# GpSimd waits for a block's landing ahead of the next block's first gather, in place of fills between the gathers of a block

## The chip, the cores and the metric

One core of a Trainium2 chip runs the whole program. The metric is the device time of one execution in microseconds; before the change it was 941.61 us, the median of three runs (941.57 to 942.03).

## The reference

Two transformer-like layers on 2048 tokens of width 128. The part that matters here is the first layer's sparse attention: every query attends to its 64 latest keys and to 32 more that an index score selects.

```python
s_i = relu(einsum('bthd,bsd->bths', q_i, k_i))
I = einsum('bths,h->bts', s_i, idx_w)          # index score of every query and key
I = where(local, inf, I); I = where(causal, -inf, I)
_, idx = top_k(I, 96)                          # 64 local keys and 32 selected ones
key_c = (c_kv @ W_uk)[bi, idx]; value = (c_kv @ W_uv)[bi, idx]
kr_sel = (x @ W_kr)[bi, idx]
...
scores = (einsum(query_c, key_c) + einsum(query_r, key_r)) * scale
out = einsum(softmax(scores), value) @ W_out
# then: layer norm, a routed feed-forward of 32 experts, and a second layer of its own
```

## The kernel before

The 2048 queries are cut into 16 tiles of 128, and a tile into 8 blocks of 16 queries. A block needs 16 x 32 selected key rows; GpSimd fetches them with four indirect DMAs of 128 rows each ("gathers") from `key_rows` in HBM into one slot of a ring of 28 slots (21 in `G`, 3 in `xT`, 4 in `w_first`). Tiles 1 to 4 (`ONE_HOT`) select by matmul instead and use no gather, and four blocks of tile 0 have fixed rows, so that 92 blocks of 128 are gathered. GpSimd waits for the selection of a tile (`idx_ready`), and from the 29th slot on for the block that last used the slot (`pv`); then it runs ahead of VectorE, which waits for a block's four gathers (`s_g`) and rotates its keys, and TensorE then transposes them. Between the gathers of one block GpSimd fills a small tile (`spacer`) and waits until the fill is done; between two blocks there is no fill. After tiles 6 to 15 it also scatters one tile's rows to `xslots`.

Of the kernel before, what the change touches and what calls it, by code (L numbers as in the profile page):

```python
# [30 lines left out]
P = 128  # L31
# [13 lines left out]
GPB = 4  # L45
# [18 lines left out]
RING = RING_G + RING_X + RING_W  # L64
NVS, NOH = 7, 6
LAG_S, LAG_M, LAG_E, LAG_R, LAG_N, LAG_T, LAG_W = 1, 2, 3, 4, 5, 6, 7
LAG_SCATTER = 6
SPACE = 64
FIXED = LW // QB
WARM_TILE, WARM_K, WARM_P, WARM_T = 10, 2, 1, 0  # L70
SHIFTS = (0, -32, -16, -4, -1, 1, 4, 16, 32)
# [24 lines left out]
def ring_order(n):  # L96

    return sum(1 for m in range(n) if m // NB not in ONE_HOT)


def gathered(o):

    return 64 * (o // RING + (1 if o % RING >= FIXED else 0))
# [166 lines left out]
def program(nc, dram, out):  # L270
    with ExitStack() as ctx:
        def sb(name, shape, dt=F32):
            return ctx.enter_context(nc.sbuf_tensor(name, shape, dt))

        def sem(name):
            return ctx.enter_context(nc.semaphore(name))
# [15 lines left out]
        rot = sb("rot", [P, 6, NT, HALF])  # L292
        rtmp = sb("rtmp", [P, 2, NT, HALF])
        rank_tab = sb("rank_tab", [P, 2, 2, HALF])
        spacer = sb("spacer", [P, SPACE])
        raw = sb("raw", [P, HALF + 1])
        dlt = sb("dlt", [P, 8, HALF + 1])
        xT = sb("xT", [P, L])
# [117 lines left out]
        s_g = [sem(f"s_g{i}") for i in range(RING)]  # L416
# [10 lines left out]
        def rotary_angles(eng, link, tmp, tables):  # L427

            cd = dlt[:, 6:7, 0:HALF].to_broadcast([P, NT, HALF])
            sd = dlt[:, 7:8, 0:HALF].to_broadcast([P, NT, HALF])  # L430
            for k in tables:
                c, sn = tab[:, 2 * k, :, :], tab[:, 2 * k + 1, :, :]
                for dst, a, b, op in ((2 * k, c, sn, ALU.subtract), (2 * k + 1, sn, c, ALU.add)):
                    link(eng.tensor_tensor(tmp[:, 0, :, :], a, cd, ALU.mult))
                    link(eng.tensor_tensor(tmp[:, 1, :, :], b, sd, ALU.mult))
                    link(eng.tensor_tensor(rot[:, dst, :, :], tmp[:, 0, :, :], tmp[:, 1, :, :], op))
# [4 lines left out]
        def scatter(pool, t):  # L441

            pool.wait_ge(s["slots_ready"], t + 1)
            pool.wait_ge(s["x1d"], t + 1)
            pool.indirect_dma_start(
                xslots, bass.IndirectOffsetOnAxis(ap=slot_in[:, t:t + 1], axis=0), xr[:, t, :], None,
                bounds_check=NSLOT - 1, oob_is_err=False).then_inc(s_sct[t % 4], 16)
# [36 lines left out]
        with nc.Block() as block:  # L484
# [98 lines left out]
            @block.gpsimd  # L583
            def _(pool):
                pool.memset(zrow[:, :], 0.0).then_inc(s["zeroed"], 1)
                pool.memset(ohsum[:, :], 0.0).then_inc(s["zeroed"], 1)
                pool.memset(klocT[:, 0:PAD], 0.0).then_inc(s["zeroed"], 1)
                pool.memset(PR[:, :, NS:], 0.0).then_inc(s["zeroed"], 1)
                pool.memset(lrow[:, :, 0:2 * DR], 0.0).then_inc(s["zeroed"], 1)

                done = [0]

                def link(ins):
                    done[0] += 1
                    ins.then_inc(s["rope_p"], 1)
                    pool.wait_ge(s["rope_p"], done[0])

                pool.wait_ge(s["rope"], 6)
                pool.wait_ge(s["ld_tab"], 16)
                rotary_angles(pool, link, QF[:, 0:4, :].rearrange("p a (b f) -> p (a b) f", f=HALF).rearrange(  # L600
                    "p (a t) f -> p a t f", a=2), (2, 0))
                pool.wait_ge(s["kr_out"], 16)
                for t in range(NT):
                    if t not in ONE_HOT:
                        pool.wait_ge(s["idx_ready"], t + 1)
                        for g in range(FIXED * GPB if t == 0 else 0, NG):
                            o = ring_order(NB * t + g // GPB)
                            if g % GPB == 0 and o == ring_clear:
                                pool.wait_ge(s["lT"], NT)
                                pool.wait_ge(s["val_out"], 32)  # L610
                                pool.wait_ge(s["kb"], 7)
                            if g % GPB == 0 and o == RING_G:
                                pool.wait_ge(s["kproj"], 4 * CHUNKS)
                                pool.wait_ge(s["kv_mm"], 2)
                            if g % GPB == 0 and o == RING - RING_W:
                                pool.wait_ge(s["w_cp"], 3)
                            if g % GPB == 0 and o >= RING:
                                pool.wait_ge(s["pv"], ring_block[o - RING] + 1)
                            if g % GPB:
                                link(pool.memset(spacer[:, :], 0.0))  # L620
                            pool.indirect_dma_start(  # L621
                                ring[o % RING][:, g % GPB, DR:], None, key_rows,
                                bass.IndirectOffsetOnAxis(ap=idx[:, t, g:g + 1], axis=0),
                            ).then_inc(s_g[o % RING], 16)
                    if t == LAG_SCATTER:
                        pool.wait_ge(s["zslots"], 64)
                    if t >= LAG_SCATTER:
                        scatter(pool, t - LAG_SCATTER)
                for t in range(NT - LAG_SCATTER, NT):
                    scatter(pool, t)  # L630
                second_gpsimd(pool)
# [1601 lines left out]
```

## Time and profile before

| | before |
|---|---|
| time, median of 3 | 941.61 us |
| the profiled execution's own time | 943.45 us |
| its span | 941.4 us |
| PE busy | 843.0 us (90%) |
| DVE busy | 679.5 us (72%) |
| ACT busy | 508.6 us (54%) |
| POOL busy | 492.9 us (52%) |
| POOL's share of the chain that ended last | 18% |
| mean granted TensorE clock | 0.899 |

The busy shares are averages over stages that differ. The chain that ended last is followed back from the last instruction, from each piece of work to what released it. PE is TensorE, DVE is VectorE, ACT is ScalarE and POOL is GpSimd; a POOL gather's busy time is the time in which GpSimd prepares and issues it, and the rows land later.

### The profile page before, as it was taken

How to read it: one execution, taken by the hardware profiler on the slowest of the kernel's cores; microseconds unless marked ns; L12 is line 12 of the kernel's file. 1: busy time of each engine (PE TensorE's matmuls, PEld its weight loads, DVE VectorE, ACT ScalarE, POOL GpSimd, SP SyncE). 2: the span in 40 equal slices, each digit the busy share in tenths (PEclk: the TensorE clock that was granted, in tenths of full speed). 3: DMA queues.
4: the chain of work that ended last, by engine and by line, in shares of the span. 5: the costliest groups of instructions: out<-in, count | busy, mean ns of one | idle time of the engine just before them, and what ended most of it. 6: DMA issues, size and time to landing. Idle time of an engine off the chain costs nothing.

```text
span 941.4 us, 17728 instructions
## 1 busy us (share of the span) xinstructions
PE 843.0 (90%) x5742; PEld 492.5 (52%) x5742; DVE 679.5 (72%) x1979; ACT 508.6 (54%) x1463; POOL 492.9 (52%) x738
## 2 busy tenths in 40 slices
PE   6879899999999999999999979968889986979784
PEld 3335456565555565656565645545559432535352
DVE  2879799888698898999899976412222389586863
ACT  5546656654468778877877744434432243334130
POOL 4610038887857777777777777777300524211200
PEclk8758999999999999999999985767698998979797
DMA  8300122122101111111111111091025100000000
GB/s 256 62 21 1 30 48 56 46 57 49 33 20 25 29 24 26 29 23 29 28 29 24 29 27 26 23 253 24 21 86 157 50 9 0 1 12 0 12 11 12
DMA packets 59642, 39.98 MB, mean 42 GB/s; under 512 B 27072, under 2 KB 51360, under 8 KB 59424
## 3 DMA queue, kind: packets, MB, share of 16 engines
q1 hardware_dynamic: 44064, 23.40, 9.7%
q0 software_dynamic: 12800, 14.15, 6.6%
q10 hardware_dynamic: 2688, 1.31, 0.5%
q8 instruction: 47, 0.77, 0.3%
q14 instruction: 43, 0.35, 0.1%
HBM read 33.31 MB, written 5.55 MB: 41 GB/s over the span
## 4 chain that ended last, share of the span: by engine, by line
PE 48%; POOL 18%; DVE 12%; issue 11%; ACT 6%; DMA 3%; SPq 0%; DVEq 0%; POOLq 0%; ACTq 0%
POOL G L621 12%; PE psK L745 6%; PE psI L655 5%; PE psS L1753 3%; PE psP L807 3%; PE psK L641 3%; ACT R L903 2%; POOL spacer L620 2%; PE psP L814 2%; PE psP L796 2%; PE psS L781 2%; DVE G L1971 2%; POOL w_first L621 2%; PE psS L784 2%; DVE SC L1115 1%
## 5 line engine op out<-in xcount | busy, mean ns | idle before, releaser
L621 POOL DMA_INDIRECT G<-key_rows,idx x284 | 284.9, 1003 | 184.7 <-DVEq L1142 85.6
L655 PE MATMUL psI<-kiT,qiT 64*128 64x512 f32 (+5 forms) x320 | 91.9, 597 | 18.0 <-ACT R L903 17.6
L999 ACT ACTIVATE PR<-PR,rinv 128x208 f32<-128x208 f32 x128 | 58.8, 459 | 74.3 <-DVE rinv L1319 74.2
L641 PE MATMUL psK<-cst 128*128 128x512 bf16 x315 | 95.8, 416 | 0.0
L1031 ACT ACTIVATE PT<-psP 128x256 f32<-128x256 f32 x128 | 48.4, 378 | 85.8 <-PE psP L814 83.7
L1115 DVE SCALAR_TENSOR_TENSOR SC<-R,w_i,SC 128x512 f32<-128x512 f32 (+5 forms) x120 | 78.4, 653 | 5.4 <-ACT R L903 2.5
L1145 DVE MAX8 top<-SC 128x8 f32<-128x128 f32 (+15 forms) x64 | 78.5, 1226 | 2.3
L903 ACT ACTIVATE R<-psI 128x512 f32<-128x512 f32 (+5 forms) x160 | 73.3, 510 | 11.6 <-PE psI L655 9.9
L1147 DVE FIND_INDEX8 idxf<-top,SC 128x8 uint32<-128x128 f32 (+15 forms) x64 | 78.2, 1222 | 0.0
L1259 DVE TENSOR_TENSOR G<-G,rank_tab 128x256 f32<-128x256 f32 x75 | 31.0, 414 | 58.9 <-DMA G<-key_rows,idx 58.7
L1548 POOL TENSOR_SCALAR rstd<-mv 128x4 f32<-128x4 f32 x12 | 3.1, 258 | 129.3 <-DVE mv L1944 129.3
L1007 ACT ACTIVATE KT<-psK 96x512 f32<-96x512 f32 x96 | 56.8, 591 | 22.1 <-PE psK L733 21.4
L733 PE MATMUL psK<-cst,G 128*96 128x128 f32 x300 | 49.8, 293 | 14.9 <-DVE G L1259 14.9
L784 PE MATMUL psS<-klocT,Q 64*128 64x80 f32 x256 | 60.0, 316 | 0.0
L745 PE MATMUL psK<-tab,kmu 128*96 128x512 bf16 x192 | 58.3, 386 | 0.8 <-DVE KT L1281 0.7
L993 ACT ACTIVATE PR<-S,nmin 128x208 f32<-128x208 f32 x128 | 58.6, 458 | 0.0
L1149 DVE MATCH_REPLACE8 SC<-top,SC 128x128 f32<-128x128 f32 (+15 forms) x48 | 58.2, 1213 | 0.0
L781 PE MATMUL psS<-KT,Q 96*32 96x128 f32 x1024 | 56.9, 296 | 0.6
L621 POOL DMA_INDIRECT w_first<-key_rows,idx x48 | 49.1, 1022 | 15.9 <-POOL spacer L620 12.3
L733 PEld LDWEIGHTS psK<-cst,G 128*96 128x96 f32 x300 | 37.2, 135 | 36.6 <-DVE G L1259 22.7
L807 PE MATMUL psP<-PT,V 80*32 80x128 f32 x256 | 55.8, 303 | 0.2 <-ACT ot_region L1040 0.2
L1311 DVE CUSTOM_DVE_ANT_0 S<-psS,cst 128x208 f32<-128x208 f32 x128 | 46.9, 366 | 11.5 <-PE psS L784 11.5
(348 smaller groups left out, 1897.7 us busy)
## 6 DMA issues: line engine op xcount, KB each, us to landing
G<-key_rows,idx POOLq DMA_INDIRECT x284, 2.4
rtmp<-idx_rows SPq DMA_DIRECT2D x32, 128.0 KB
xslots<-zrow SPq DMA_DIRECT2D x4, 320.0 KB, 9.1
SC<-xslots SPq DMA_DIRECT2D x8, 160.0 KB
yslots<-SC ACTq DMA_DIRECT2D x8, 160.0 KB, 2.6
V<-val_rows SPq DMA_DIRECT2D x15, 80.0 KB
xr<-in_x SPq DMA_DIRECT2D x1, 1024.0 KB, 9.5
qiT<-in_w_gate SPq DMA_DIRECT2D x4, 256.0 KB, 4.3
```

The costliest lines, as they stand in the source:

```text
L621: pool.indirect_dma_start(ring[o % RING][:, g % GPB, DR:], None, key_rows, bass.IndirectOffsetOnAxis(ap=idx[:, t, g:g + 1], axis=0),).then ...
L641: pe.matmul(ps[:, :].rearrange("p (a n) -> p a n", a=2), warm_w, warm_x, start=True, stop=True, skip_group_check=True)
L655: pe.matmul(psI[i][:, 0:w], lhs, kiT[64 * i:64 * i + 64, CH * c:CH * c + w], start=True, stop=True).then_inc(s["i_mm"], 1)
L733: mm = pe.transpose(psK[0:KW, P * j:P * (j + 1)], ring[ring_order(n) % RING][:, j, :], ident)
L745: mm = pe.matmul(psK[0:KW, :], key_part[part][:, kt, :], one_hot[o % NOH], start=(kt == 0 and part == 0), stop=(kt == kts - 1 and part == ...
L781: pe.matmul(ps[32 * j:32 * j + 32, 0:P], qb[0:KW, 32 * j:32 * j + 32], KT[0:KW, n % 2, j, :], start=True, stop=True, skip_group_check=True)
L784: pe.matmul(ps[:, P:NS], qb[2 * DR:, :], klocT[2 * DR:, w0:w0 + WIN], start=True, stop=True, skip_group_check=True).then_inc(s["s_mm"], 1)
L807: pe.matmul(o, V[:, t % 2, b, :], PT[0:WIN, n % 2, P:2 * P], start=True, stop=False, skip_group_check=True)
L903: act.activation(R[:, (m // 2) % 2, 2 * pair + i, 0:w], psI[i][:, 0:w], ACT.Relu).then_inc(s["i_relu"], 1)
L1115: dve.scalar_tensor_tensor(out=dst, in0=R[:, m % 2, h, 0:w], scalar=w_i[:, h:h + 1], in1=dst, op0=ALU.mult, op1=ALU.add).then_inc(s["comb" ...
L1145: ins = dve.max(out=top[:, r, :], in_=a)
L1147: ins = dve.max_index(out=idxf[:, 8 * r:8 * r + 8], in_max=top[:, r, :], in_values=a)
```

## The change

The fill between the gathers of a block goes, with its tile. Ahead of a block's first gather GpSimd now waits until all four gathers of the gathered block before it have landed.

```diff
-SPACE = 64
...
-        spacer = sb("spacer", [P, SPACE])
...
                             if g % GPB == 0 and o >= RING:
                                 pool.wait_ge(s["pv"], ring_block[o - RING] + 1)
-                            if g % GPB:
-                                link(pool.memset(spacer[:, :], 0.0))
+                            if g % GPB == 0 and o > FIXED:
+                                pool.wait_ge(s_g[(o - 1) % RING], gathered(o - 1))
                             pool.indirect_dma_start(
                                 ring[o % RING][:, g % GPB, DR:], None, key_rows,
                                 bass.IndirectOffsetOnAxis(ap=idx[:, t, g:g + 1], axis=0),
                             ).then_inc(s_g[o % RING], 16)
```

`gathered(o)` is the count that the slot's semaphore has when block `o` has landed: 64 for each use of the slot, 16 from each gather.

## Rows read from the trace of the kernel before

**Rows 1.** The gather's line L621: ns min/median/max and start us; landing from issue.

```profile
L621 POOL DMA_INDIRECT G<-key_rows,idx x284: 942/952/1910, 29.2 to 663.7; - x142
...
DMA to landing us min/median/max: 2.2/2.4/6.3
```

**Rows 2.** Timeline of GpSimd: start us, duration us, instruction, [idle before <-releaser].

```profile
129.95 0.95 POOL L621 DMA_INDIRECT G<-key_rows,idx  x1 [78.07 <-DVEq L1142]
...
170.14 0.94 POOL L621 DMA_INDIRECT G<-key_rows,idx  x1 [0.30 <-issue]
...
218.40 0.17 POOL L620 MEMSET spacer<- 128x64 f32 x1
218.83 0.95 POOL L621 DMA_INDIRECT xT<-key_rows,idx  x1 [0.27 <-POOL spacer L620]
...
277.73 0.97 POOL L621 DMA_INDIRECT G<-key_rows,idx  x1 [7.56 <-DVEq L1142]
```

**Rows 3.** Timeline of VectorE: its rotation of the last gathered block.

```profile
666.11 0.42 DVE L1259 TENSOR_TENSOR G<-G,rank_tab 128x256 f32<-128x256 f32 x1 [4.98 <-DMA G<-key_rows,idx]
```

## The prediction

> GpSimd's gather stream sets the end of the attention stage. From tile 8's first gather at 277.73 us it issues nearly without a break, and VectorE waited 4.98 us for the last block's landing before it rotated it at 666.11 us [rows 2, 3]. What delays that landing delays everything behind it, one for one.
>
> Before, a block takes four gathers of 0.95 us, three fills with their gaps (0.17 + 0.27 us), and 0.30 us of plain issue between two gathers: 5.4 us at best [rows 1, 2]. From 277.73 to 666.11 us the 64 blocks of tiles 8 to 15 took about 5.9 us each, with seven scatters of some 1.3 us taken off.
>
> After, the fills go, which saves about 0.14 us at each of three places, since two gathers with nothing between them still stand 1.25 us apart [rows 2]. But the stream stops after every block: the last gather lands 2.4 us after its start [rows 1], so a block takes 3 x 1.25 + 2.4 + up to 0.3 us to start again, 6.15 to 6.45 us, and a little more where gathers run long. I take 6.4. The scatters hide in the landing wait.
>
> The sum: tiles 5 to 7 (24 blocks from 129.95 us) end at about 284 us, past the 277.73 us at which tile 8's selection is there [rows 2]; 64 blocks more end at about 693 us instead of 666. The kernel grows by 27 us, to 968 us. Slack ahead of the early tiles absorbs nothing of this, because the stream itself ends last.
>
> The strongest way to not slower: back-to-back gathers stand closer than 1.25 us, land in the 2.2 us of the minimum, and lose none of the half microsecond by which blocks now exceed their 5.4 us; a block then takes about 5.8 us and the time is about 937 us.
>
> I predict 968 us, with a range of 948 to 994 us; faster by over 0.2%: 0.10, within 0.2%: 0.04, slower by over 0.2%: 0.86.

## The result and the profile after

The kernel became slower by nearly a tenth.

| | before | after |
|---|---|---|
| time, median of 10 runs | 942.29 us | 1032.56 us |
| lowest and highest | 939.26 to 943.54 us | 1025.78 to 1036.92 us |
| ratio after/before, 95% interval | | 1.0957, [1.0928, 1.0985] |
| the profiled execution's own time | 943.45 us | 1033.31 us |
| its span | 941.4 us | 1031.3 us |
| PE busy | 843.0 us (90%) | 880.6 us (85%) |
| DVE busy | 679.5 us (72%) | 680.4 us (66%) |
| ACT busy | 508.6 us (54%) | 509.9 us (49%) |
| POOL busy | 492.9 us (52%) | 441.5 us (43%) |
| DMA's share of the chain that ended last | 3% | 12% |
| mean granted TensorE clock | 0.899 | 0.856 |

GpSimd does less work and the kernel takes longer: what grew is its idle time. The gather's line answers to [rows 1]; it is L619 now. The columns are ns min/median/max and the first and last start in us, then who ended GpSimd's idle time before it (us, times), and the landing from issue.

```profile
L619 POOL DMA_INDIRECT G<-key_rows,idx x284: 942/947/1865, 29.6 to 758.5; - x142
...
  DMA G<-key_rows,idx: 140.2, 63
...
  DMA w_first<-key_rows,idx: 18.3, 9
  DMA xT<-key_rows,idx: 18.1, 9
...
DMA to landing us min/median/max: 2.3/2.4/5.9
```

One gather costs what it did (947 ns in the median, 952 before) and lands as soon as it did (2.4 us in the median). New are the 81 waits that the profile puts down to a landing of selected rows, 177 us together; before there was none.

GpSimd's timeline after, answering to [rows 2] (start us, duration us, instruction, [idle before <-releaser]): the first block of tile 5, the first gather of tile 8, and a late block, each block with the next one's first gather.

```profile
127.96 0.95 POOL L619 DMA_INDIRECT G<-key_rows,idx  x1 [72.49 <-DVEq L1140]
129.21 0.95 POOL L619 DMA_INDIRECT G<-key_rows,idx  x1 [0.30 <-issue]
130.47 0.95 POOL L619 DMA_INDIRECT G<-key_rows,idx  x1 [0.31 <-issue]
131.72 0.95 POOL L619 DMA_INDIRECT G<-key_rows,idx  x1 [0.30 <-issue]
134.34 0.95 POOL L619 DMA_INDIRECT G<-key_rows,idx  x1 [1.67 <-DMA G<-key_rows,idx]
...
300.64 0.97 POOL L619 DMA_INDIRECT G<-key_rows,idx  x1 [0.64 <-issue]
...
734.16 0.95 POOL L619 DMA_INDIRECT G<-key_rows,idx  x1 [2.22 <-DMA G<-key_rows,idx]
735.42 0.95 POOL L619 DMA_INDIRECT G<-key_rows,idx  x1 [0.30 <-issue]
736.67 0.95 POOL L619 DMA_INDIRECT G<-key_rows,idx  x1 [0.30 <-issue]
737.92 0.94 POOL L619 DMA_INDIRECT G<-key_rows,idx  x1 [0.30 <-issue]
741.03 0.95 POOL L619 DMA_INDIRECT G<-key_rows,idx  x1 [2.16 <-DMA G<-key_rows,idx]
```

VectorE's timeline after, answering to [rows 3]: the rotation of that late block, and the last one.

```profile
740.31 0.43 DVE L1257 TENSOR_TENSOR G<-G,rank_tab 128x256 f32<-128x256 f32 x1 [4.99 <-DMA G<-key_rows,idx]
...
760.88 0.43 DVE L1257 TENSOR_TENSOR G<-G,rank_tab 128x256 f32<-128x256 f32 x1 [6.03 <-DMA G<-key_rows,idx]
```

Two things are read here. The last landing moved from 666.11 to 760.88 us, by 94.8 us, and what follows it takes 270.4 us (1031.3 - 760.88) against 275.3 before: the loss lies ahead of the last landing, all of it. And a block now has two parts: from its first gather to its fourth, 3.76 us; and from the fourth to the next block's first, called its tail here. The tail of the first block shown is 2.62 us, that of the late one 3.11: VectorE starts on the landed rows 2.39 us after the last gather's start, and GpSimd only 0.72 us behind it (741.03 - 740.31).

Worked out from the starts of all gathers of tiles 8 to 15: from first to fourth 3.86 us on average, tail 3.34 us (median 3.12); before, 4.60 and 1.45 us.

### The profile page after: what moved, and what is told of

Read it like the earlier page. It is cut to its first block, busy times and chain, and to the rows that moved or that the text cites. A ratio compares the mean times of both kernels' runs of the same rounds, so it can differ in the third digit from the quotient of the medians.

```text
span 1031.3 us, 17515 instructions
## 1 busy us (share of the span) xinstructions
PE 880.6 (85%) x5742; PEld 502.7 (49%) x5742; DVE 680.4 (66%) x1979; ACT 509.9 (49%) x1463; POOL 441.5 (43%) x462
## 4 chain that ended last, share of the span: by engine, by line
PE 46%; POOL 13%; DMA 12%; issue 11%; DVE 10%; ACT 6%; SPq 0%; POOLq 0%; DVEq 0%; ACTq 0%
POOL G L619 8%; DMA G<-key_rows,idx 8%; PE psK L743 6%; PE psI L653 5%; PE psS L1751 3%; PE psP L805 3%; PE psK L639 2%; ACT R L901 2%; PE psP L812 2%; PE psP L794 2%; PE psS L779 2%; POOL w_first L619 2%; PE psS L782 2%; POOL xT L619 2%; DVE G L1969 1%
## 5 line engine op out<-in xcount | busy, mean ns | idle before, releaser
L619 POOL DMA_INDIRECT G<-key_rows,idx x284 | 281.6, 991 | 294.5 <-DMA G<-key_rows,idx 135.5
L653 PE MATMUL psI<-kiT,qiT 64*128 64x512 f32 (+5 forms) x320 | 96.1, 621 | 24.4 <-ACT R L901 24.3
L639 PE MATMUL psK<-cst 128*128 128x512 bf16 x315 | 101.1, 435 | 5.5 <-ACT KT L1005 5.5
L731 PE MATMUL psK<-cst,G 128*96 128x128 f32 x300 | 56.0, 319 | 44.2 <-DVE G L1257 44.0
L731 PEld LDWEIGHTS psK<-cst,G 128*96 128x96 f32 x300 | 39.4, 146 | 75.2 <-DVE G L1257 63.2
L782 PE MATMUL psS<-klocT,Q 64*128 64x80 f32 x256 | 63.8, 334 | 0.0
L619 POOL DMA_INDIRECT w_first<-key_rows,idx x48 | 47.0, 980 | 34.1 <-DMA w_first<-key_rows,idx 13.8
L779 PE MATMUL psS<-KT,Q 96*32 96x128 f32 x1024 | 60.5, 313 | 0.6
L805 PE MATMUL psP<-PT,V 80*32 80x128 f32 x256 | 59.0, 318 | 0.2 <-ACT ot_region L1038 0.2
L794 PE MATMUL psP<-cst,PR 128*128 128x128 f32 x256 | 57.8, 313 | 0.1
```

Of the source, the lines that this page charges most:

```text
L619: pool.indirect_dma_start(ring[o % RING][:, g % GPB, DR:], None, key_rows, bass.IndirectOffsetOnAxis(ap=idx[:, t, g:g + 1], axis=0),).then ...
L639: pe.matmul(ps[:, :].rearrange("p (a n) -> p a n", a=2), warm_w, warm_x, start=True, stop=True, skip_group_check=True)
L653: pe.matmul(psI[i][:, 0:w], lhs, kiT[64 * i:64 * i + 64, CH * c:CH * c + w], start=True, stop=True).then_inc(s["i_mm"], 1)
L731: mm = pe.transpose(psK[0:KW, P * j:P * (j + 1)], ring[ring_order(n) % RING][:, j, :], ident)
L779: pe.matmul(ps[32 * j:32 * j + 32, 0:P], qb[0:KW, 32 * j:32 * j + 32], KT[0:KW, n % 2, j, :], start=True, stop=True, skip_group_check=True)
L782: pe.matmul(ps[:, P:NS], qb[2 * DR:, :], klocT[2 * DR:, w0:w0 + WIN], start=True, stop=True, skip_group_check=True).then_inc(s["s_mm"], 1)
```

## The experiments

The four kernels differ in what GpSimd does around its gathers, and in nothing else; each edit is shown against the changed kernel. They shared seven runs of the kernel before on the same chip, 942.28 us (941.23 to 945.91). The theory, "serial landing", is that the wait puts the landing of a block's last gather, and GpSimd's restart behind it, into every block. Its rival, "unpaced gathers", is that gathers without fills between them land late, and that the wait only shows it.

### Neither fills nor the wait

```diff
-                            if g % GPB == 0 and o > FIXED:
-                                pool.wait_ge(s_g[(o - 1) % RING], gathered(o - 1))
```

> Neither the fills nor the landing wait: gathers of all blocks follow each other. Theory 'serial landing' (the wait puts the last gather's landing and GpSimd's restart, some 3.1 us, into every block): a block falls from 7.2 us to 4 x 1.25 us plus what gathers run long, about 5.3 us, less than the 5.9 us of before, and the last landing comes at 620 to 645 us instead of 666 us, where TensorE's own pace of about 4.2 us a block begins to bind: 900 to 925 us. Rival 'unpaced gathers' (without fills the gathers of a block land late, and the wait only shows it): landings past 2.4 us also here, and a time near the changed kernel's 1032 us, above 1000 us.

Measured: 901.07 us, ratio to before 0.9558 [0.9531, 0.9585]. VectorE's timeline has its last rotation here:

```profile
622.86 0.42 DVE L1255 TENSOR_TENSOR G<-G,rank_tab 128x256 f32<-128x256 f32 x1 [4.13 <-DMA G<-key_rows,idx]
```

GpSimd's timeline shows the gathers 1.25 us apart across the border of a block as well (the gather at 436.16 is a block's first); the scatter at 446.39 stands between two tiles:

```profile
434.91 0.94 POOL L617 DMA_INDIRECT G<-key_rows,idx  x1 [0.30 <-issue]
436.16 0.95 POOL L617 DMA_INDIRECT G<-key_rows,idx  x1 [0.30 <-issue]
...
445.14 0.94 POOL L617 DMA_INDIRECT G<-key_rows,idx  x1 [0.30 <-issue]
446.39 1.02 POOL L443 DMA_INDIRECT xslots<-xr,slot_in  x1 [0.30 <-issue]
447.71 0.97 POOL L617 DMA_INDIRECT G<-key_rows,idx  x1 [0.30 <-issue]
```

The median landing was 2.5 us, against 2.4, and none took more than 4.1. Unpaced gathers land nearly as before, and leaving out the fills alone gains 41 us. The rival falls, and the wait by itself costs 131.5 us (1032.56 - 901.07).

The expectation thought that TensorE's pace would begin to bind. What the rows show is that GpSimd waited for a tile's selection, longest ahead of tile 8:

```profile
275.65 0.97 POOL L617 DMA_INDIRECT G<-key_rows,idx  x1 [15.74 <-DVEq L1138]
```

So tile 8 began hardly earlier than before (275.65 us, before 277.73), and the gain lies behind it: 5.43 us a block in tiles 8 to 15, against 6.07.

### The fills put back, the wait kept

```diff
+                            if g % GPB:
+                                link(pool.memset(spacer[:, :], 0.0))
```

The fill's tile comes back with it.

> The fills put back, the landing wait kept. 'Serial landing': three fills cost some 0.14 us each and the tail of 3.1 us stays, so a block takes 7.6 us and the time is about 1032 + 88 x 0.42 = 1069 us (1055 to 1080). 'Unpaced gathers': with the fills back the landing is prompt again, and the time falls below 1000 us.

Measured: 1088.87 us, ratio 1.1531 [1.1462, 1.16]: the other way from the rival's, and 20 us beyond the theory's. The tail stayed (3.27 us on average in tiles 8 to 15), but with fills the way from first to fourth gather took 4.52 us against 3.86, 0.66 us and not 0.42. Its timeline shows where: the gap behind a fill is 0.27 us, but 0.51 to 0.56 us once or twice in each block of tiles 8 to 15.

```profile
709.05 0.94 POOL L623 DMA_INDIRECT w_first<-key_rows,idx  x1 [2.33 <-DMA w_first<-key_rows,idx]
710.00 0.17 POOL L622 MEMSET spacer<- 128x64 f32 x1
710.67 0.95 POOL L623 DMA_INDIRECT w_first<-key_rows,idx  x1 [0.51 <-POOL spacer L622]
711.63 0.17 POOL L622 MEMSET spacer<- 128x64 f32 x1
712.34 0.94 POOL L623 DMA_INDIRECT w_first<-key_rows,idx  x1 [0.55 <-POOL spacer L622]
713.28 0.17 POOL L622 MEMSET spacer<- 128x64 f32 x1
713.72 0.95 POOL L623 DMA_INDIRECT w_first<-key_rows,idx  x1 [0.27 <-POOL spacer L622]
```

These long gaps are no work of the landing wait. The kernel before has them too, 70 among the 192 fills of tiles 8 to 15 and none in tiles 5 to 7, at the very same gathers of the same blocks:

```profile
369.55 0.95 POOL L621 DMA_INDIRECT G<-key_rows,idx  x1 [0.27 <-POOL spacer L620]
370.50 0.17 POOL L620 MEMSET spacer<- 128x64 f32 x1
371.22 0.95 POOL L621 DMA_INDIRECT G<-key_rows,idx  x1 [0.56 <-POOL spacer L620]
```

What makes them no run shows.

### The wait set one block further back

```diff
-                            if g % GPB == 0 and o > FIXED:
-                                pool.wait_ge(s_g[(o - 1) % RING], gathered(o - 1))
+                            if g % GPB == 0 and o > FIXED + 1:
+                                pool.wait_ge(s_g[(o - 2) % RING], gathered(o - 2))
```

> No fills; GpSimd waits for the landing of the block before the last one instead of the last one, so the wait instruction stays but what it waits for landed some 3 us before. 'Serial landing': a block takes 5.3 to 5.7 us and the time is 900 to 945 us, near the kernel with neither. Rival 'the wait as an instruction' (a further wait in front of a gather costs some half a microsecond even when it is met): a block of 5.8 us or more, above 945 us.

Measured: 896.87 us, ratio 0.9523 [0.949, 0.9556], slightly below the forecast's lower end. The wait is still there, and the timeline shows that a block's first gather, behind it, stands the plain 0.30 us off that any two gathers do (434.73 - 433.48 = 1.25 us):

```profile
433.48 0.94 POOL L619 DMA_INDIRECT G<-key_rows,idx  x1 [0.30 <-issue]
434.73 0.94 POOL L619 DMA_INDIRECT G<-key_rows,idx  x1 [0.30 <-issue]
435.97 0.94 POOL L619 DMA_INDIRECT G<-key_rows,idx  x1 [0.30 <-issue]
```

So it is at 61 of the 64 first gathers of tiles 8 to 15; two of the others waited for a tile's selection, and one for a late landing, 1.60 us.

A wait for something already landed is nearly free; what costs is to wait for the gather just issued. This kernel and the one with neither differ by 4 us, and their runs just overlap (895.45 to 900.35 and 899.88 to 902.55, four runs each). The gather stream has no part in that: the last block's rotation stands at 622.45 us here and at 622.86 there, and what follows it took 271.0 and 275.6 us.

```profile
622.45 0.42 DVE L1257 TENSOR_TENSOR G<-G,rank_tab 128x256 f32<-128x256 f32 x1 [4.15 <-DMA G<-key_rows,idx]
```

### The other wait moved off the landing wait

From the 29th slot on two waits stand in front of a block's first gather: for the slot's last reader, and behind it for the landing. Here the first is made one gather earlier.

```diff
-                            if g % GPB == 0 and o >= RING:
-                                pool.wait_ge(s["pv"], ring_block[o - RING] + 1)
+                            if g % GPB == GPB - 1 and RING <= o + 1 < len(ring_block):
+                                pool.wait_ge(s["pv"], ring_block[o + 1 - RING] + 1)
```

> The landing wait as changed, but the wait for the ring slot's last reader (pv) is moved from in front of a block's first gather to in front of the fourth gather of the block before, so that the landing wait stands alone. In the changed kernel's trace a block's last gather to the next block's first is about 2.6 us up to the 28th slot, where only the landing is waited for, and 3.1 us from the 29th on, where both waits stand there. If the second wait after the landing makes that half microsecond: 3.1 falls to 2.6 us in 68 blocks, and the time falls by about 34 us to 998 us (990 to 1010). If it is the landing itself that is later in that stage: no change, 1025 to 1037 us.

Measured: 1013.91 us, ratio 1.0754 [1.0701, 1.0807]: 18.7 us below the changed kernel, about half of what was expected and clear of no change. The median tail of tiles 8 to 15 fell from 3.12 to 2.71 us. GpSimd and VectorE in a late block:

```profile
729.68 0.94 POOL L619 DMA_INDIRECT G<-key_rows,idx  x1 [0.30 <-issue]
732.29 1.01 POOL L619 DMA_INDIRECT G<-key_rows,idx  x1 [1.67 <-DMA G<-key_rows,idx]
```

```profile
732.06 0.42 DVE L1257 TENSOR_TENSOR G<-G,rank_tab 128x256 f32<-128x256 f32 x1 [5.63 <-DMA G<-key_rows,idx]
...
738.55 0.43 DVE L1257 TENSOR_TENSOR G<-G,rank_tab 128x256 f32<-128x256 f32 x1 [5.70 <-DMA G<-key_rows,idx]
```

The landing still takes 2.38 us (732.06 - 729.68), and GpSimd now follows it by 0.23 us instead of 0.72. The same holds in all blocks in which VectorE was waiting already, so that its start marks the landing: 0.71 to 0.75 us in 46 of 46 in the changed kernel; here 0.23 to 0.24 in 36, and 0.72 to 0.73 in five. Those five end a tile, where a scatter follows and the wait for the next tile's selection stands in front of the same gather. So the further wait lengthened the restart by half a microsecond, though it was long met: the slot of the changed kernel's gather at 741.03 us was last rotated at 544.46 us. The last landing came 22.3 us earlier (738.55 against 760.88). The expected 34 us were half a microsecond in all of 68 blocks; in tiles 8 to 15 a block fell by 0.37 us in the mean (7.19 to 6.82), as tile borders kept the half microsecond and the way to the fourth gather grew by 0.04; and what follows the last landing took 274.9 us, against 270.4. Why a wait that is met costs this beside one that is pending, the trace doesn't show.

## Why the prediction had the direction right and the size wrong

The main cause of the measured 90 us is the wait for the block just issued: it turns the landing of every block's last gather into time in which GpSimd issues nothing. With the wait alone taken out, and no fills either, the kernel took 901.07 us instead of 1032.56; with the wait kept but aimed at the block before the last one, 896.87 us. The prediction had this mechanism. It made the cost of a block's end too small, 2.65 us from the fourth gather's start to the next block's first gather, called the tail here; measured were 3.34 us in tiles 8 to 15.

- **That the gather stream sets the end of the attention stage: right.** The last block's rotation moved by 94.8 us (666.11 to 760.88 us), and the span by 89.9 us (941.4 to 1031.3).
- **That leaving out the fills saves about 0.14 us at three places of a block: right in a quiet block, too little over the stage.** In tiles 8 to 15 the way from a block's first to its fourth gather took 4.60 us on average before, and 3.85 without fills and without the wait: 0.75 us, not 0.42. Of the 192 gaps behind a fill there, 70 were 0.52 to 0.56 us and not 0.27. The whole comes near the prediction's price by luck: 0.42 us over the 88 blocks from tile 5 on is 37 us, and the kernel without fills and wait was 41 us faster than before; but it gained them in the 64 blocks from tile 8 on, since the selection of tile 8 held its first gather until 275.65 us (277.73 before).
- **That two gathers stand 1.25 us apart and the last lands 2.4 us after its start: right in a quiet block.** A late block of the changed kernel took 3.76 us to its fourth gather and 2.39 us more to VectorE's start. The Trainium skill, page "DMA: Bandwidth & Descriptors", section "Anatomy of one DMA — SWDGE (gpsimd) path", puts a DMA's fixed time at about 2 us, most of it completion that the size doesn't change. The trace agrees in size: 2.2 to 2.3 us at the least, 2.4 in the median.
- **That the scatters hide in the landing wait: right.** With a scatter in it, the tail ahead of tile 8 was 3.14 us, like the quiet ones beside it.
- **That GpSimd starts again within 0.3 us of the landing: wrong, and the step that failed, with the next.** It took 0.71 to 0.75 us in all 46 blocks where it can be read, each with the wait for the ring slot in front of the same gather, though that wait was long met; with that wait made one gather earlier it took 0.23 us. The prediction counted the landing wait alone; the other one stands just above it in the diff and got no price. Moving it gave back 18.7 us of the time (1013.91 us instead of 1032.56). The Trainium skill, page "Perfetto Trace Analysis", section "Identifying Dependency Chains", says that an instruction that waits on several engines may have further instructions put ahead of it that carry the added conditions. It gives no price, and the traces list no such instruction, only the 0.5 us.
- **That the median landing stands for every block: wrong.** A block that waits pays for each landing as it comes, and the mean is longer than the median. In tiles 8 to 15 the tail was 3.34 us on average, 3.12 in the median. In tiles 5 to 7, where all but the last four blocks have no wait for the ring slot, quiet tails were 2.6 us and the mean was 3.3: tile 8's first gather went out at 300.64 us, not at the forecast's 284.

Together: the prediction took 6.4 us a block, and the 64 blocks of tiles 8 to 15 took 7.19 ((760.88 - 300.64) / 64). The 0.79 us too little are 0.11 on the way to the fourth gather (3.86 against 3.75), about 0.47 in the median tail (3.12 against 2.65), which is the restart, and about 0.2 of late landings. Times 64 that is 51 us, and tile 8's late start adds 17: the 68 us by which the last landing missed its forecast, and nearly the 64.6 us by which the time did (1032.56 against 968).

The prediction's sum for its rival, 937 us, doesn't come out of its own terms: 64 blocks of 5.8 us from 277.73 us end at 649 us, 17 us earlier than before, which makes 924 us. Its forecast doesn't rest on that.

The late landings (about 0.2 us a block, 14 us over tiles 8 to 15) show best where the weights of the next stage are loaded. In the changed kernel, from 690 to 715 us, the table by stages (us, busy us (x) of each engine, granted clock, DMA share, GB/s) has:

```profile
690.00:715.00 25.00, 15.31 (x83) 8.91 (x82) 2.38 (x12) 6.91 (x23) 10.75 (x12) 0.50 0.89 231
```

The DMA engines are busy for 0.89 of it, and GpSimd's timeline has the two longest waits of tiles 8 to 15:

```profile
703.61 0.97 POOL L619 DMA_INDIRECT G<-key_rows,idx  x1 [4.00 <-DMA G<-key_rows,idx]
...
713.51 0.94 POOL L619 DMA_INDIRECT G<-key_rows,idx  x1 [5.17 <-DMA G<-key_rows,idx]
```

The kernel before met late landings too: the three blocks rotated at 621.89, 629.18 and 634.46 us landed 5.6 to 6.0 us after their fourth gather's start, and VectorE waited for them (the number in brackets). But GpSimd had gone on issuing in the meantime, and with the fourth block, at 637.08 us, nothing was lost: four blocks in 24.4 us are 6.1 us each, the pace of the whole stage.

```profile
612.73 0.42 DVE L1259 TENSOR_TENSOR G<-G,rank_tab 128x256 f32<-128x256 f32 x1 [4.94 <-DMA G<-key_rows,idx]
621.89 0.42 DVE L1259 TENSOR_TENSOR G<-G,rank_tab 128x256 f32<-128x256 f32 x1 [8.37 <-DMA G<-key_rows,idx]
629.18 0.43 DVE L1259 TENSOR_TENSOR G<-G,rank_tab 128x256 f32<-128x256 f32 x1 [6.50 <-DMA G<-key_rows,idx]
634.46 0.43 DVE L1259 TENSOR_TENSOR G<-G,rank_tab 128x256 f32<-128x256 f32 x1 [4.48 <-DMA G<-key_rows,idx]
637.08 0.43 DVE L1259 TENSOR_TENSOR G<-G,rank_tab 128x256 f32<-128x256 f32 x1 [0.70 <-DMA G<-key_rows,idx]
```

The stream that ran ahead paid the late landings once, as latency; the stream that waited lost issue time that it could not make up, some 6 us in its two late tails (6.27 and 6.12 us, against 3.12 in the median). That the weight loads, and in tiles 5 to 7 other transfers, make the landings late fits the DMA share, but no run took those loads away.

The lower mean clock of TensorE (0.856 against 0.899) reads as a result and not as a second cause, though no run changed the clock alone. It fell where TensorE waited for keys (0.78 from 301 to 761 us, and 0.50, the lower of its two levels, 1.2 GHz, in the stretch above, where it was busy for 15.31 of 25 us), while what set the pace there was GpSimd's gathers; and the part behind the last landing did not get longer.

## What to carry to other kernels

A wait for the transfer just issued costs its whole landing and the restart each time, here 2.1 us of GpSimd's time in a block (a tail of 3.34 us on average, against 1.25 between two gathers without a wait) and 131.5 us of the kernel's; the same wait aimed one block further back cost nothing that could be measured and bounds what is in flight all the same. When a landing is put in series, price it by its mean under the stage's own traffic, not by its median. Read the restart from a place with the same waits in front of the instruction; the trace before had no gather that waited for another's landing, so its price was a guess. Where a fill between issues is on the stream that ends last, ask what it is for: here the kernel without it was 41 us faster.

## What the runs showed of the hardware that was not expected

A met semaphore wait in front of a gather that also waits for a landing lengthened GpSimd's restart from 0.23 to 0.72 us; the same wait in front of a gather that waits for nothing left the way from first to fourth gather at 3.81 us in the median, against 3.76. With both the slot's wait and a landing wait in front of a gather, and both met, two gathers still stood 1.25 us apart.

A gather behind a fill started 0.27 us after the fill or 0.51 to 0.56 us after it, the latter at 70 of 192 places in tiles 8 to 15 and at none in tiles 5 to 7. With the landing wait added, which moved every start, the long gaps stood at the same 70 places. What they hang on is open.

A scatter between two tiles, 1.0 us and its gap, cost nothing in the changed kernel, since it ran while GpSimd would have waited: the gather before tile 8 started at 297.50 us and tile 8's first at 300.64, a tail of 3.14 us like any other.
